# Row maxima of two query blocks taken head by head on VectorE, with the causal mask added there

## The chip, the cores and the metric

The kernel runs on one core of a Trainium2 chip. The metric is device microseconds (us) of one execution; the time of a kernel is the median of several runs. TensorE is PE in the profile, VectorE is DVE, ScalarE is ACT, GpSimd is POOL and SyncE, which issues most DMAs, is SP.

## What is computed

Two layers over 8 batches of 512 tokens of width 128. The change lies in the first step, a causal attention with 16 heads, whose queries and keys are expanded from 8 to 32 columns per head:

```python
q_lr = jnp.einsum('bhtd,hdr->bhtr', q, Wq_lsr)
k_lr = jnp.einsum('bhtd,hdr->bhtr', k, Wk_lsr)
scores = jnp.einsum('bhir,bhjr->bhij', q_lr, k_lr) * scale
scores = jnp.where(causal_mask, jnp.float32(-jnp.inf), scores)
attn = jax.nn.softmax(scores, axis=-1)
y = jnp.einsum('bhij,bhjd->bhid', attn, v)
```

A mixture of experts follows, and then a second layer (a token-mixing scan and a small network). Neither is touched.

## The kernel before

The program has four blocks in a row: setup, attention, experts, second layer. All engines finish one before they start the next. In the attention block a group is 4 heads of one batch, so there are 32 groups (`GROUPS`), numbered t. The scores are computed twice. The first time (`unit1`, lines 593 to 610) is only for the largest score of each query row, the number that the softmax subtracts. The second time (`unit2`) gives transposed scores with that maximum already subtracted; ScalarE takes their exponentials and `pv` multiplies these with the values.

`unit1` works through a group in six units, numbered u, from the list `UNITS1` of (query block, heads, heads in one PSUM bank). Unit 0 is query block 0 with 4 heads in one bank, unit 1 is block 1 with 4 heads in two banks. Units 2 and 3 are block 2 (384 keys), two heads each, and units 4 and 5 are block 3 (512 keys), two heads each, with one head in a bank. PE writes the products of a unit into PSUM, then for each bank a mask product adds -1e30 to the keys that a query must not see: identity times `mask4` (line 608). In the units 2 to 5 that is eight mask products of 128 columns a group. Then one `tensor_reduce` of DVE (line 875) takes the negated maxima of the unit's heads. Two pairs of banks (`A`) alternate: unit u needs the banks that unit u-2 had, so PE waits before it until DVE has taken the maxima of unit u-2 (semaphore `max_taken`, line 601).

The order on PE is written out by hand in `ORDER = "22P122S122S122S122S11"` for each group number q: a 1 is a unit of `unit1` of group q, a 2 is a unit of `unit2` of group q-2, P is `pv` of group q-3, and S are four slots (S0 to S3) for small things. S0 turns the split maxima of group q-1 (`turn_maxima`, line 668), which needs DVE's `split_maxima` (lines 877 to 887: four short instructions after the last maximum of a group). S2 turns the output of group q-3, which DVE then divides (lines 895 and 899). S1 and S3 hold work of the batch that changes with q mod 4: turns of x and of the normalized x (0), the query and key projections (1), the output product in S1 (2), the value projection in S1 and the turn of the result in S3 (3). In the last groups most of S1 and S3 is empty. `unit2` writes into two single banks that ScalarE empties. All small results in the slots share one bank, `C`, and each waits for the reader of the one before.

The order on DVE in a group: `split_maxima` of the group before, maximum of unit 0, statistics of the next x (q mod 4 = 0), maximum of unit 1, then the normalization (0), the copy of V (3) or the addition of the output product (2, line 904), maximum of unit 2, division, maxima of units 3, 4 and 5.

The mask tiles are made once by POOL at the start of the block (lines 538 to 552), between two pieces of its other work. In the groups with q mod 4 = 1 and 2 POOL also splits the next batch's projected queries and keys into bf16 parts (lines 559 to 565).

Of the kernel before, what the change touches and what calls it, by code (L numbers as in the profile page):

```python
# [20 lines left out]
BF16 = mybir.dt.bfloat16  # L21
ALU = mybir.AluOpType
# [3 lines left out]
P = 128  # L26
D = 128
B, T = 8, 512
NB = T // P
H, DH, RANK = 16, 8, 32  # L30
HG = 4
NG = H // HG
NPART = 3
STACK = NPART * NPART * DH
# [7 lines left out]
NEG = -1.0e30  # L42
# [11 lines left out]
def wait(eng, sem, value):  # L54

    if not (isinstance(value, int) and value <= 0):
        eng.wait_ge(sem, value)
# [18 lines left out]
def build(nc, ctx, a, out):  # L76
# [46 lines left out]
    with ExitStack() as c:  # L123
        attention(nc, a, lambda n, s, dt=F32: sb(n, s, dt, c), sem, ps, xT, ident, identb, neghalf,
                  mod[0], col, WqP, WkP, WvT, WoT, gab, Qs, Ks, x_in, x_loaded)
# [227 lines left out]
def attention(nc, a, sb, sem, ps, xT, ident, identb, neghalf, mod, col, WqP, WkP, WvT, WoT, gab, Qs, Ks,  # L353
# [15 lines left out]
    Vg = [sb(f"Vg{p}", [P, NB, HG, 32]) for p in range(2)]  # L369
    mask4 = sb("mask4", [P, HG, P], BF16)  # L370
    maskT = sb("maskT", [P, 2, P], BF16)
    mask_f = sb("mask_f", [P, P])
    nmax = [sb(f"nmax{p}", [P, NB, HG]) for p in range(2)]
    nrest = sb("nrest", [P, NB, HG])
# [21 lines left out]
    init_done, mask_done = sem("init_done"), sem("mask_done")  # L396
# [4 lines left out]
    s1_filled, max_taken, s2_filled, exp_done = sem("s1_filled"), sem("max_taken"), sem("s2_filled"), sem("exp_done")  # L401
# [6 lines left out]
    RING = 2  # L408
# [18 lines left out]
    N1, N2 = len(UNITS1), len(UNITS2)  # L427
# [7 lines left out]
    def s1_banks(u):  # L435
        ib, heads, per = UNITS1[u]
        n = (ib + 1) * P
        banks = A[u % 2][:, 0:len(heads) // per, :]
        return banks[:, :, 0:n * per].rearrange("p k (h n) -> p k h n", h=per)
# [4 lines left out]
    def groups(group):  # L444

        for q in range(GROUPS + LAG):
            group(q)

    def projected(q):

        return q // NG + 1 if q // NG + 1 < B else None
# [11 lines left out]
    with nc.Block() as block:  # L463
# [65 lines left out]
        @block.gpsimd  # L529
        def _(pool):  # L530
            def rstd_of(b):
                pool.wait_ge(stats_chain, 2 * NB * (b + 1))
                pool.tensor_scalar(rstd[:], mv[:, :, 1], EPS, None, ALU.add).then_inc(pool_chain, 1)  # L533
                pool.wait_ge(pool_chain, 2 * b + 1)
                pool.tensor_tensor(rstd[:], rstd[:], neghalf[:], ALU.pow).then_inc(pool_chain, 1)

            rstd_of(0)
            pool.memset(mask_f[:], 0.0).then_inc(mask_done, 1)
            pool.wait_ge(mask_done, 1)
            pool.affine_select(out=mask_f[:], in_=mask_f[:], compare_op=ALU.is_ge, fill=NEG, base=0,  # L540
                               pattern=[[-1, P]], channel_multiplier=1).then_inc(mask_done, 1)
            pool.wait_ge(mask_done, 2)
            for h in range(HG):
                pool.tensor_copy(mask4[:, h, :], mask_f[:]).then_inc(mask_done, 1)
            pool.wait_ge(mask_done, 6)
            pool.memset(mask_f[:], 0.0).then_inc(mask_done, 1)
            pool.wait_ge(mask_done, 7)
            pool.affine_select(out=mask_f[:], in_=mask_f[:], compare_op=ALU.is_ge, fill=NEG, base=0,
                               pattern=[[1, P]], channel_multiplier=-1).then_inc(mask_done, 1)
            pool.wait_ge(mask_done, 8)  # L550
            for h in range(2):
                pool.tensor_copy(maskT[:, h, :], mask_f[:]).then_inc(mask_done, 1)

            def split(b, k):

                n = SPLITS * (2 * b + k)
                pool.wait_ge(full_ready, 2 * b + k + 1)
                wait(pool, parts_stored, 32 * b)
                pool.tensor_copy(part[:, k, 0, :], full[k][:]).then_inc(split_chain, 1)  # L559
                pool.wait_ge(split_chain, n + 1)  # L560
                pool.tensor_tensor(rest[k][:], full[k][:], part[:, k, 0, :], ALU.subtract).then_inc(split_chain, 1)
                pool.wait_ge(split_chain, n + 2)
                pool.tensor_copy(part[:, k, 1, :], rest[k][:]).then_inc(split_chain, 1)
                pool.wait_ge(split_chain, n + 3)
                pool.tensor_tensor(part[:, k, 2, :], rest[k][:], part[:, k, 1, :], ALU.subtract).then_inc(split_chain, 1)

            def spread_v(t):

                b, g = divmod(t, NG)
                pool.wait_ge(v_copied, b + 1)  # L570
                wait(pool, pv_done, t - 1)
                pool.tensor_copy(Vg[g % 2][:, :, :, 0:DH],  # L572
                                 V[b % 2][:, :, g * HG * DH:(g + 1) * HG * DH].rearrange("p n (h d) -> p n h d", h=HG)
                                 ).then_inc(vg_ready, 1)

            def group(q):
                nb, g1 = projected(q), q % NG
                if q >= LAG:
                    spread_v(q - LAG)
                if g1 == 0 and nb:  # L580
                    rstd_of(nb)
                if g1 in (1, 2) and nb:
                    split(nb, g1 - 1)

            for k in range(2):
                split(0, k)
            pool.wait_ge(init_done, INIT)
            groups(group)
# [3 lines left out]
        def _(pe):  # L592
            def unit1(t, u):

                ib, heads, per = UNITS1[u]
                n = (ib + 1) * P
                b, g = divmod(t, NG)
                if u == 0:
                    pe.wait_ge(qk_loaded, LOADS * (t + 1))

                pe.wait_ge(max_taken, N1 * t + (u + 1))
                banks = s1_banks(u)
                for k in range(banks.shape[1]):
                    for j in range(per):
                        h = g * HG + heads[k * per + j]
                        pe.matmul(banks[:, k, j, :], Qs[b % 2][0:STACK, h, ib * P:(ib + 1) * P], Ks[b % 2][0:STACK, h, 0:n],  # L606
                                  start=(j == 0), stop=False, skip_group_check=True)
                    last = pe.matmul(banks[:, k, :, n - P:n], identb[:], mask4[:, 0:per, :],  # L608
                                     start=False, stop=True, skip_group_check=True)
                last.then_inc(s1_filled, 1)  # L610

            def unit2(t, u):
# [82 lines left out]
            def project_v(b):  # L695
                take_c(v_copied, b + 1)
                for n in range(NB):
                    last = pe.matmul(C[:, n * P:(n + 1) * P], hT[:, n * P:(n + 1) * P], WvT[:], start=True, stop=True)
                last.then_inc(v_filled, 1)
# [30 lines left out]
            def group(q):  # L730
                u1 = u2 = slots = 0
                for kind in ORDER:
                    if kind == "1":
                        if q < GROUPS:
                            unit1(q, u1)
                        u1 += 1
                    elif kind == "2":
                        if q >= LAG:
                            unit2(q - LAG, u2)
                        u2 += 1  # L740
                    elif kind == "P":
                        if q - LAG - 1 >= 0:
                            pv(q - LAG - 1)
                    else:
                        slot(q, slots)
                        slots += 1
# [3 lines left out]
            project(0, 0)  # L750
            project(0, 1)
            project_v(0)
            pe.wait_ge(mask_done, 10)
            pe.wait_ge(init_done, INIT)
            groups(group)
            pv(GROUPS - 1)
# [80 lines left out]
        def _(dve):  # L837
# [26 lines left out]
            def unit1(t, u):  # L864
                ib, heads, per = UNITS1[u]
                dve.wait_ge(s1_filled, N1 * t + u + 1)
                banks = s1_banks(u)
                dst = nmax[t % 2][:, ib, heads[0]:heads[-1] + 1]
                if per > 1:
                    dst = dst.rearrange("p (k h) -> p k h", h=per)  # L870
                    if banks.shape[1] == 1:
                        dst, banks = dst[:, 0, :], banks[:, 0, :, :]
                else:
                    banks = banks[:, :, 0, :]
                dve.tensor_reduce(dst, banks, AX_X, ALU.max, negate=True).then_inc(max_taken, 1)  # L875

            def split_maxima(t):
# [1035 lines left out]
```

## Time and profile before

| what | value |
|---|---|
| median of 3 runs | 837.01 us (835.99 to 837.82) |
| the profiled execution's own time | 836.8 us |
| its span in the trace | 835.1 us |
| busy in the span | PE 685.5, DVE 564.5, ACT 427.0, POOL 265.4 us |
| DVE maxima, line 875 | 192 instructions, 196.6 us |
| PE mask products, line 608 | 321 in the trace, 76.3 us |

Busy time of PE is modelled for its ends and matmuls overlap, so what one of them costs is read from the distance between the starts of neighbours. The same holds for short neighbours on DVE.

### The profile page before, as it was taken

To read this page: it belongs to the slowest core of one execution; us is meant where nothing else is said; L and a number is where in the kernel's file an instruction comes from. 1 tells how busy PE (TensorE), PEld (TensorE's weight loads), DVE (VectorE), ACT (ScalarE), POOL (GpSimd) and SP (SyncE) were. 2 spreads that over 40 slices of the span, in tenths; PEclk is the share of its full clock that TensorE was granted. 3 is DMA by queue.
4 is the path that set the end of the run, shared out by engine and by line. 5 is a ranking of instruction groups with operands and counts; after the bars stand their busy time and mean duration, and the time that the engine had idled before them with its cause. 6 is when DMAs were issued, how large, how long until landed. Compare 5 with 4: busy or idle time off the path is not lost. (4 is left out here: it accounts for less than half of the span.)

```text
span 835.1 us, 13193 instructions
## 1 busy us (share of the span) xinstructions
PE 685.5 (82%) x4296; PEld 403.0 (48%) x4327; DVE 564.5 (68%) x1214; ACT 427.0 (51%) x788; POOL 265.4 (32%) x372
## 2 busy tenths in 40 slices
PE   3538999999999999999747779799925678887876
PEld 2324656565656666656437634366612233333332
DVE  3446677777777787877168677566617778888860
ACT  0103666666666766666523312277612346566665
POOL 6413030303030312200054437400045556566440
PEclk9996999999999999999965579999956789999999
DMA  5023122232223221210080001223210000000000
GB/s 117 15 95 109 51 71 94 68 97 72 96 72 97 72 92 57 92 61 14 1 281 1 1 19 52 60 71 80 70 32 14 5 14 25 26 25 26 13 13 26
DMA packets 42605, 47.91 MB, mean 57 GB/s; under 512 B 7008, under 2 KB 35568, under 8 KB 42544
## 3 DMA queue, kind: packets, MB, share of 16 engines
q1 hardware_dynamic: 38000, 42.65, 16.4%
q0 software_dynamic: 2496, 4.42, 1.8%
q8 instruction: 35, 0.57, 0.3%
q10 hardware_dynamic: 2048, 0.05, 0.2%
q14 instruction: 26, 0.21, 0.1%
HBM read 30.83 MB, written 15.88 MB: 56 GB/s over the span
## 5 line engine op out<-in xcount | busy, mean ns | idle before, releaser
L875 DVE TENSOR_REDUCE nmax<-ps 128x4 f32<-128x512 f32 (+2 forms) x192 | 196.6, 1040 | 78.9 <-PE ps L608 45.5
L811 ACT ACTIVATE PR<-ps 128x512 f32<-128x512 f32 x320 | 173.5, 596 | 59.9 <-PE ps L638 28.9
L606 PE MATMUL ps<-Ks,Qs 72*128 72x384 bf16 (+3 forms) x512 | 114.9, 310 | 12.4 <-DMA Ks<-qk_parts 11.7
L628 PE MATMUL ps<-Qs,Ks 75*128 75x512 bf16 (+3 forms) x512 | 112.8, 303 | 1.7
L1675 PE MATMUL ps<-relu,Wc 128*128 128x512 f32 x128 | 67.1, 632 | 14.3 <-ACT relu L1744 13.8
L651 PE MATMUL ps<-PR,Vg 128*32 128x512 f32 (+3 forms) x1024 | 77.0, 442 | 1.9 <-issue 1.9
L608 PE MATMUL ps<-mask,identb 128*128 128x128 bf16 (+1 forms) x321 | 76.3, 238 | 0.0
L606 PEld LDWEIGHTS ps<-Ks,Qs 72*128 72x128 bf16 x512 | 45.0, 101 | 45.5 <-issue 22.7
L1606 POOL DMA_INDIRECT back<-sorted_out,pos_i x32 | 33.7, 1054 | 84.4 <-POOLq L1066 75.9
L628 PEld LDWEIGHTS ps<-Qs,Ks 75*128 75x128 bf16 x512 | 45.7, 99 | 20.5 <-ACT PR L811 2.1
L651 PEld LDWEIGHTS ps<-PR,Vg 128*32 128x32 f32 x1024 | 30.6, 110 | 45.2 <-issue 39.8
L1736 ACT ACTIVATE xnt<-ps,nmean_t,rstd_t 128x128 f32<-128x128 f32 x64 | 24.1, 456 | 49.9 <-POOL nmean_t L1625 49.9
L1744 ACT ACTIVATE relu<-s_mlp,b1p,w1p 128x512 f32<-128x512 f32 x64 | 49.0, 805 | 0.0
L572 POOL COPY Vg<-V 128x128 f32<-128x128 f32 x32 | 9.2, 289 | 116.7 <-PE ps L651 116.7
L792 ACT ACTIVATE yT<-ps 128x512 f32<-128x512 f32 x32 | 19.1, 597 | 52.7 <-PE ps L651 52.7
L1232 PE MATMUL ps<-gu_w,tn 128*128 x80 | 42.6, 616 | 0.0
L1675 PEld LDWEIGHTS ps<-relu,Wc 128*128 128x128 f32 x128 | 21.2, 192 | 42.9 <-ACT relu L1744 35.2
L608 PEld LDWEIGHTS ps<-mask,identb 128*128 128x128 bf16 x352 | 35.5, 101 | 9.0 <-issue 6.9
L1145 POOL DMA_INDIRECT sorted_in<-rows,pos_i x32 | 31.4, 981 | 22.4 <-DVE later L1447 13.0
L559 POOL CAST part<-full 128x512 bf16<-128x512 f32 x16 | 9.8, 612 | 82.8 <-ACT full L782 82.8
L638 PE MATMUL ps<-maskT,identb 128*128 128x256 bf16 x128 | 35.4, 276 | 0.0
L533 POOL TENSOR_SCALAR rstd_a<-mv_a 128x4 f32<-128x4 f32 x8 | 1.8, 229 | 102.8 <-DVE mv_a L848 102.8
(267 smaller groups left out, 1401.8 us busy)
## 6 DMA issues: line engine op xcount, KB each, us to landing
Qs<-qk_parts SPq DMA_DIRECT2D x96, 96.0 KB
Ks<-qk_parts SPq DMA_DIRECT2D x96, 96.0 KB
qk_parts<-part SPq DMA_DIRECT2D x16, 384.0 KB, 2.9
sorted_in<-zeros_m SPq DMA_DIRECT2D x4, 660.0 KB, 8.6
tin<-sorted_in SPq DMA_DIRECT2D x40, 66.0 KB, 2.0
sorted_out<-tout SPq DMA_DIRECT2D x20, 128.0 KB, 1.8
x_in<-in_L_attn_x_dram SPq DMA_DIRECT2D x8, 256.0 KB, 2.8
out_dram<-y_out SPq DMA_DIRECT2D x8, 256.0 KB, 2.3
```

The source lines that it names most:

```text
L606: pe.matmul(banks[:, k, j, :], Qs[b % 2][0:STACK, h, ib * P:(ib + 1) * P], Ks[b % 2][0:STACK, h, 0:n], start=(j == 0), stop=False, skip_gr ...
L608: last = pe.matmul(banks[:, k, :, n - P:n], identb[:], mask4[:, 0:per, :], start=False, stop=True, skip_group_check=True)
L628: pe.matmul(bank[:, at:at + T - jb * P], Ks[b % 2][0:MAX_ROW + NPART, h, jb * P:(jb + 1) * P], Qs[b % 2][0:MAX_ROW + NPART, h, jb * P:T], ...
L638: last = pe.matmul(bank.rearrange("p (k n) -> p k n", k=4)[:, 0:4:3, :], identb[:], maskT[:], start=False, stop=True, skip_group_check=True)
L651: last = pe.matmul(Y[32 * hh:32 * hh + 32, jb * P:T], Vg[odd][:, jb, hh, :], PR[odd][:, hh, at:at + n], start=(jb == 0), stop=(jb == NB - ...
L811: act.activation(dst, src, ACT.Exp).then_inc(exp_done, 1)
L875: dve.tensor_reduce(dst, banks, AX_X, ALU.max, negate=True).then_inc(max_taken, 1)
L1145: pool.indirect_dma_start(sorted_in, bass.IndirectOffsetOnAxis(pos_i[:, n:n + 1], 0), rows[:, n, :], None).then_inc(scattered, 16)
L1232: pe.matmul(TGU[t % AHEAD], tn[t % AHEAD][:], w, start=True, stop=True).then_inc(t_gu, 1)
L1606: pool.indirect_dma_start(back[b % 2][:, n, :], None, sorted_out, bass.IndirectOffsetOnAxis(pos_i[:, NB * b + n:NB * b + n + 1], 0)).then_ ...
L1675: pe.matmul(O2, Wc[:, p, :], r[p % RR][:], start=(p == 0), stop=(p == HP - 1)).then_inc(relu_used, 1)
L1744: act.activation(r[p % RR][:], units[:], ACT.Relu, bias=b1p[:, p:p + 1], scale=w1p[:, p:p + 1]).then_inc(relu_ready, 1)
```

## The change

The units 2 to 5 lose their mask products. DVE replaces their four `tensor_reduce` by eight `tensor_tensor_reduce`, one for each head: it adds a mask row tile from SBUF to the scores from PSUM, negates, writes the sum in bf16 to a tile `masked` that nothing reads, and gives the smallest value as the accumulated result. The mask row is zero but for its last 128 columns. The units 0 and 1 are unchanged.

```diff
+    mask_row = sb("mask_row", [P, T], BF16)
+    masked = sb("masked", [P, 2, HG, T], BF16)
@@ GpSimd, mask tiles
-            pool.wait_ge(mask_done, 6)
+            pool.tensor_copy(mask_row[:, T - P:T], mask_f[:]).then_inc(mask_done, 1)
+            pool.memset(mask_row[:, 0:T - P], 0.0).then_inc(mask_done, 1)
+            pool.wait_ge(mask_done, 8)
@@ TensorE, unit1
-                        pe.matmul(banks[:, k, j, :], Qs[b % 2][0:STACK, h, ib * P:(ib + 1) * P], Ks[b % 2][0:STACK, h, 0:n],
-                                  start=(j == 0), stop=False, skip_group_check=True)
-                    last = pe.matmul(banks[:, k, :, n - P:n], identb[:], mask4[:, 0:per, :],
-                                     start=False, stop=True, skip_group_check=True)
+                        last = pe.matmul(banks[:, k, j, :], Qs[b % 2][0:STACK, h, ib * P:(ib + 1) * P], Ks[b % 2][0:STACK, h, 0:n],
+                                  start=(j == 0), stop=(per == 1), skip_group_check=True)
+                    if per > 1:
+                        last = pe.matmul(banks[:, k, :, n - P:n], identb[:], mask4[:, 0:per, :],
+                                         start=False, stop=True, skip_group_check=True)
@@ TensorE, before the groups
-            pe.wait_ge(mask_done, 10)
+            pe.wait_ge(mask_done, 12)
@@ VectorE, unit1
                 else:
-                    banks = banks[:, :, 0, :]
+                    n = (ib + 1) * P
+                    wait(dve, max_taken, RING + N1 * t)
+                    for k, h in enumerate(heads):
+                        last = dve.tensor_tensor_reduce(masked[:, ib - 2, h, 0:n], banks[:, k, 0, :], mask_row[:, T - n:T], -1.0, -NEG,
+                                                        ALU.add, ALU.min, nmax[t % 2][:, ib, h:h + 1])
+                    last.then_inc(max_taken, 1)
+                    return
                 dve.tensor_reduce(dst, banks, AX_X, ALU.max, negate=True).then_inc(max_taken, 1)
```

## Rows read from the trace of the kernel before

**Rows 1.** Windows of four groups: length, busy of PE, PEld, DVE, ACT, POOL, PEclk, DMA.
```profile
250.17:260.60 10.43, 10.37 (x98) 6.18 (x95) 8.95 (x15) 6.48 (x12) 1.33 (x2) 1.00 0.31 100
260.61:271.27 10.66, 10.60 (x108) 7.27 (x106) 7.89 (x13) 6.97 (x13) 0.29 (x1) 1.00 0.28 91
271.27:282.47 11.20, 10.54 (x105) 6.74 (x102) 9.31 (x24) 7.75 (x14) 1.51 (x3) 1.00 0.18 55
282.47:293.58 11.11, 11.05 (x100) 6.55 (x98) 7.53 (x11) 7.85 (x14) 6.16 (x9) 1.00 0.26 79
```

**Rows 2.** Groups of instructions by form: busy us, mean ns, idle before.
```profile
L608 PE MATMUL ps<-mask,identb 128*128 128x128 bf16 x256 | 57.3, 224 | 0.0
L875 DVE TENSOR_REDUCE nmax<-ps 128x2 f32<-128x1024 f32 x64 | 75.5, 1219 | 18.0 <-PE ps L608 18.0
L875 DVE TENSOR_REDUCE nmax<-ps 128x2 f32<-128x768 f32 x64 | 60.5, 948 | 7.7 <-PE ps L608 7.7
L875 DVE TENSOR_REDUCE nmax<-ps 128x4 f32<-128x512 f32 x32 | 22.0, 688 | 33.4 <-remote 33.4
```

**Rows 3.** Timeline of PE, start us and us, units 4 and 5 of one group.
```profile
267.39 0.22 PE L608 MATMUL ps<-mask,identb 128*128 128x128 bf16 x1
267.45 0.38 PE L606 MATMUL ps<-Ks,Qs 72*128 72x512 bf16 x1
...
267.73 0.38 PE L606 MATMUL ps<-Ks,Qs 72*128 72x512 bf16 x1
```

**Rows 4.** Timeline of DVE in the group from 250.17.
```profile
253.99 0.75 DVE L904 SCALAR_TENSOR_TENSOR xT<-ps,mod,xT 128x512 f32<-128x512 f32 x1 [0.30 <-PE ps L709]
...
256.05 0.94 DVE L875 TENSOR_REDUCE nmax<-ps 128x2 f32<-128x768 f32 x1
257.21 2.35 DVE L875 TENSOR_REDUCE nmax<-ps 128x2 f32<-128x1024 f32 x2 [0.22 <-PE ps L608]
```

**Rows 5.** Timeline of PE's weight loads in the same group, first load of unit 5.
```profile
257.05 0.10 PEld L606 LDWEIGHTS ps<-Ks,Qs 72*128 72x128 bf16 x1 [0.21 <-DVE nmax L875]
```

**Rows 6.** Timeline of DVE, maximum of unit 3 in the groups from 260.61 and 271.27.
```profile
266.33 0.95 DVE L875 TENSOR_REDUCE nmax<-ps 128x2 f32<-128x768 f32 x1
...
277.67 0.95 DVE L875 TENSOR_REDUCE nmax<-ps 128x2 f32<-128x768 f32 x1
```

**Rows 7.** Timeline of PE in the group from 271.27, slot 3 and unit 5.
```profile
277.90 0.63 PE L665 MATMUL ps<-ident,xn 128*128 128x128 f32 x4 [0.60 <-DVE yn L899]
...
278.92 0.38 PE L606 MATMUL ps<-Ks,Qs 72*128 72x512 bf16 x1
```

**Rows 8.** Timeline of DVE across the end of the group from 282.47.
```profile
290.24 2.35 DVE L875 TENSOR_REDUCE nmax<-ps 128x2 f32<-128x1024 f32 x2 [1.08 <-PE ps L608]
...
292.83 0.63 DVE L883 TENSOR_TENSOR nrest<-nmax,npart 128x16 f32<-128x16 f32 x1
...
293.70 1.01 DVE L887 TENSOR_TENSOR npart<-nrest,npart 128x16 bf16<-128x16 f32 x1
```

**Rows 9.** Timeline of PE there, slot 0 of the next group.
```profile
294.77 0.40 PE L665 MATMUL ps<-identb,npart 128*128 128x128 bf16 x4
```

**Rows 10.** Timeline of DVE before the groups: four short instructions in a row.
```profile
28.04 0.38 DVE L848 BATCH_NORM_AGGREGATE mv_a<-stats_a 128x2 f32<-128x6 f32 x4
```

**Rows 11.** One line's instructions: ns min, median and max.
```profile
L848 DVE BATCH_NORM_AGGREGATE mv_a<-stats_a x32: 146/148/183, 28.0 to 317.1; 128x2 f32<-128x6 f32 x32
```

**Rows 12.** Groups by form, elsewhere in the kernel: two inputs, one in PSUM.
```profile
L1460 DVE SCALAR_TENSOR_TENSOR hid<-sil,ps 128x512 f32<-128x512 f32 x16 | 11.0, 687 | 0.8
L1828 DVE TENSOR_TENSOR_SCAN mx<-tdB,ps 128x512 f32<-128x512 f32 x8 | 9.8, 1222 | 18.2 <-PE ps L1670 18.2
```

**Rows 13.** Timeline of PE and DVE in the first groups and in a late one.
```profile
73.83 0.61 PE L665 MATMUL ps<-identb,npart 128*128 128x128 bf16 x4 [1.76 <-DVE npart L887]
...
362.65 0.26 DVE L895 RECIPROCAL rec<-ps 128x16 f32<-128x16 f32 x1 [0.31 <-PE ps L665]
```

**Rows 14.** Window inside group 2, columns as in the first group of rows.
```profile
78.00:82.00 4.00, 4.00 (x20) 2.35 (x19) 1.69 (x2) 2.32 (x4) 0.00 (x0) 0.50 0.40 127
```

**Rows 15.** Timeline of POOL after the mask tiles are made.
```profile
36.15 0.61 POOL L559 CAST part<-full 128x512 bf16<-128x512 f32 x1 [3.29 <-ACT full L782]
```

More of the change, by code:

```diff
@@ L544, in _ @@
                 pool.tensor_copy(mask4[:, h, :], mask_f[:]).then_inc(mask_done, 1)
-            pool.wait_ge(mask_done, 6)
+            pool.tensor_copy(mask_row[:, T - P:T], mask_f[:]).then_inc(mask_done, 1)
+            pool.memset(mask_row[:, 0:T - P], 0.0).then_inc(mask_done, 1)
+            pool.wait_ge(mask_done, 8)
             pool.memset(mask_f[:], 0.0).then_inc(mask_done, 1)
-            pool.wait_ge(mask_done, 7)
+            pool.wait_ge(mask_done, 9)
             pool.affine_select(out=mask_f[:], in_=mask_f[:], compare_op=ALU.is_ge, fill=NEG, base=0,
                                pattern=[[1, P]], channel_multiplier=-1).then_inc(mask_done, 1)
-            pool.wait_ge(mask_done, 8)
+            pool.wait_ge(mask_done, 10)
             for h in range(2):
```

## The prediction

> **What bounds the kernel now.** I read the profile's busy shares first: PE is busiest, and in the slices that hold the attention it is at 9 tenths or more. Then windows over four neighbouring groups, one of each kind [rows 1]. I call them by their start: D (250.17, q mod 4 = 2), A (260.61, 3), B (271.27, 0), C (282.47, 1). They take 43.40 us together. PE is busy nearly all of A, C and D and lacks 0.66 us in B; DVE is busy 7.5 to 9.3 us of each. So PE sets the pace and DVE has 2 to 3.6 us to spare. But DVE's spare time lies at the start of a group, behind the maximum of unit 0. At the end of a group PE waits for it closely, and that is where the change puts more work. So shares don't decide this; the timeline around units 3 to 5 does.
>
> The weak points: in D the maximum of unit 3 ends at 256.99 [rows 4] and PE loads the weights of unit 5 at 257.05, having waited for it [rows 5]. In B slot 3 waits 0.60 us for the division, which stands behind the maximum of unit 2 on DVE [rows 7]. After C the split of the maxima ends at 294.71 [rows 8], and slot 0 starts at 294.77 [rows 9].
>
> **What PE saves.** A mask product of 128 columns reads 224 ns [rows 2], but the next matmul starts 0.06 us behind it [rows 3]. That is its price: 0.12 us for each of units 2 to 5, 0.48 us a group, 15.4 us in 32 groups if PE were bound everywhere. At half clock, as in group 2 [rows 14], the price doubles.
>
> **What DVE pays.** A reduction takes 688 ns for 512 elements and 1219 ns for 1024 [rows 2]: 1.037 ns an element and 0.157 us fixed. Two of 1024 in a row take 2.35 us [rows 4], so the second adds 1.13 us: behind a neighbour only 0.07 us is fixed. An instruction with two inputs, one of them in PSUM, takes 687 ns for 512 elements [rows 12], the same. So a pair of 384 costs 0.468 + 0.555 = 1.02 us where one reduction of 768 took 0.948: 0.075 us more in each of units 2 and 3. Four of 512 cost 3 x 0.601 + 0.688 = 2.49 us where two reductions took 2.355: 0.135 us more. To that comes what each of the eight pays for giving the accumulated value; call it c. The trace of before has no such instruction. The bounds: below, c = 0, since the reductions also give a small result and pay nothing extra. Above, 0.21 us, a short instruction that runs alone (the four of the split stand about 0.21 us apart where nothing disturbs them; compare 148 ns for one of [rows 11] plus a gap). I take 0.077 us: four short instructions in a row take 0.38 us [rows 10], one alone 0.148 [rows 11], so one more behind a neighbour costs (0.38 - 0.148) / 3. Something has to write the value after the last element, and this is the nearest row to that. Nothing excludes a gain of the kernel if c is small.
>
> The Trainium skill, "VectorE: DVE Perf Modes", section "Two Vector instructions with no wait between them", states that an operation that also writes out its accumulator is two instructions, the main one and an accumulator read. By that rule c isn't zero; it gives no price, and no row of before shows one. The same page's section on the errata gives 120 + FD cycles for a source in PSUM, at 0.96 GHz an estimate of 0.658 us for 512 elements; the trace has 0.60 behind a neighbour. Taken for the whole instruction it would make c 0.057 and the total, by the sum below, +1.2 us.
>
> **The sum, group by group.** A shift is how much later than now a point of PE comes (negative: earlier), counted inside the group.
> - A: PE would reach unit 5 at 267.73 [rows 3] less 0.36 (units 2 to 4) = 267.37. DVE ends unit 3 now at 267.28 [rows 6]; two dearer pairs make it 267.43 + 4c, and PE starts 0.06 behind: 267.49 + 4c. Unit 5 itself loses 0.12. Shift -0.36 + 4c.
> - B: the statistics and the normalization keep DVE busy ahead of unit 2, so PE's gain in units 2 and 3 only makes slot 3's wait longer. Unit 3's maximum ends at 278.62 [rows 6], then 278.77 + 4c, unit 5 at 278.83 + 4c instead of 278.92 [rows 7]. Shift -0.21 + 4c.
> - C: its maxima have slack before unit 5, but slot 0 of the next group hangs on the split. The maximum of unit 4 starts at 290.24 for want of scores [rows 8], so 0.36 earlier, and the four take 0.135 + 4c more. Shift of slot 0: -0.22 + 4c.
> - D: the chain starts with the addition at 253.99, which waits for the output product [rows 4] and isn't moved. From there DVE has no gap until unit 3 is done. Unit 5 comes 0.15 + 4c later and is 0.12 shorter. Shift +0.03 + 4c.
>
> A batch shifts by -0.76 + 16c, with c = 0.077 by +0.47 us. Groups 3 to 27 are 6.25 batches: +2.9 us. In the last four groups of `unit1` DVE waits 0.31 us for slot 2 before the division [rows 13], which takes in unit 2's extra; what is left is 0.075 + 2c - 0.12, about +0.1 each, three times: +0.3 us. Group 0 and group 1 hang on DVE too (slot 0 waits 1.76 us for the split [rows 13]): followed in the same way their slots shift by about 0.05 + 8c and 0.06 + 8c, together +1.3 us. Group 2 runs at half clock and is bound by PE: -8 x 0.11 = -0.9 us. Total +3.6 us.
>
> **What costs nothing.** The two more POOL instructions for the mask row (about 0.25 and 0.2 us, by their neighbours) fall before a 3.29 us gap of POOL [rows 15], and PE waits for the first loads long after that. The added DVE wait asks for the maxima of the group before, all done when unit 2 comes up; behind it queue units 2 to 5 and the split, and none of them is held. The loads and the transfer of the maxima are issued most of a group before their use, so a shift of a few tenths is covered. Taking away a PE wait in front of a bank isn't part of the change: the count in `max_taken` stays.
>
> **Rivals.**
> 1. The accumulated value is nearly free (c up to 0.03). For it: the reductions' small result is. At c = 0 the batches give -4.8 us and the ends -0.9: 831 us; at 0.03 it is 835 us. This is the faster side. It decides at c = 0.033 (-0.2%), and the sum is zero at about 0.047.
> 2. The value is written by something that doesn't overlap its neighbours, c = 0.12 to 0.21. Each 0.01 us of c costs about 1.2 us (6.25 x 16 + 20 times), so 846 to 857 us. For it: short instructions with a wait between them do stand 0.2 us apart. Against it: here no wait lies between. POOL's split could do the same in C alone, since small DVE instructions stretch from 0.17 to 0.63 and 1.01 us beside it [rows 8]; eight groups of C and 0.5 us would be 4 us.
> 3. The instruction runs at half rate, as the scan does: 1222 ns for 512 elements with one input in PSUM [rows 12]. Then a group's DVE work grows by 4 x 0.53 + 4 x 0.40 = 3.7 us over a mean of 8.4 [rows 1], DVE bounds every group at about 12.4 us where the mean is 10.85, and the time is about 885 us. A scan feeds each result into the next element, though, and a minimum needs only a comparison.
> 4. PE's saving counts in full, because the waits at unit 5 dissolve in idle time elsewhere: -15 us, 822 us. Against it speak the waits of [rows 5, 7].
>
> **How the numbers follow.** Forecast (c from 0.04 to 0.12, 836 to 846 us) 0.54; rival 1 0.22; rival 2 0.16; rival 3 0.03; rival 4 0.05. The profiled execution took 836.8 us, 0.2 below the median of 837.0, so I predict 836.8 + 3.6 + 0.2 = 840.6 us. The low end 831.5 takes in nearly all of rival 1, the high end 851 half of rival 2; what is left outside is about 0.18. A measurement here can tell 0.2% (1.7 us) from no change. Faster is rivals 1 and 4 with hardly any of the forecast: 0.27. Same is the forecast's part with c from 0.04 to 0.061: 0.16. Slower is the rest, 0.57.
>
> **What would show it.** In the changed kernel's trace: matmuls of 512 columns 0.22 apart in units 4 and 5, and 256 fewer mask products. Starts of the new instructions 0.60 + c apart (0.68) for 512 elements. Unit 5 in D waiting for the maximum of unit 3 by about 0.7 us, and in A by 0.4. Slot 0 after C still right behind the split. The batch at 43.9 us instead of 43.40. If the starts are 0.60 apart, rival 1 holds; if the batch grows although they are 0.60 apart, the tracking of the chains is wrong. If DVE has hardly any idle time left in a group, rival 2 or 3 holds. Wrong would be, above all, the size of c, since sixteen of it stand in each batch.

## The result and the profile after

| | before | changed |
|---|---|---|
| median of 6 runs | 837.35 us | 831.70 us (830.30 to 833.39) |
| ratio to before | | 0.9931, 95% interval 0.9916 to 0.9945 |
| span of the profiled execution | 835.1 us | 830.9 us |
| DVE busy in it | 564.5 us | 569.2 us |
| PE busy in it | 685.5 us | 679.0 us |

The change makes the kernel 0.7% faster (about 5.8 us). The forecast was 840.6 us, slower by 0.4%. So the sign was wrong; the time lies at the low end, just inside the range, and is that of the first rival.

The new instruction shows in the changed kernel's groups of instructions by form (busy us, mean ns, idle before):

```profile
L882 DVE CUSTOM_DVE_ANT_0 masked<-ps,mask_row 128x512 bf16<-128x512 f32 x128 | 80.7, 687 | 10.2 <-PE ps L610 10.2
L882 DVE CUSTOM_DVE_ANT_0 masked<-ps,mask_row 128x384 bf16<-128x384 f32 x128 | 65.6, 550 | 6.2 <-PE ps L610 6.1
L882 DVE DVE_READ_ACCUMULATOR2_ANT nmax<- 128x1 f32 x256 | 21.1, 83 | 0.0
```

It is two instructions: the main one, 687 ns for 512 elements as I had it from [rows 12], and a read of the accumulator of 83 ns. DVE's timeline at the end of kind D (start us, us) says what the read costs (two of the four new instructions):

```profile
253.09 0.69 DVE L882 CUSTOM_DVE_ANT_0 masked<-ps,mask_row 128x512 bf16<-128x512 f32 x1
253.70 0.08 DVE L882 DVE_READ_ACCUMULATOR2_ANT nmax<- 128x1 f32 x1
253.70 0.69 DVE L882 CUSTOM_DVE_ANT_0 masked<-ps,mask_row 128x512 bf16<-128x512 f32 x1
254.31 0.08 DVE L882 DVE_READ_ACCUMULATOR2_ANT nmax<- 128x1 f32 x1
```

The main instructions start 0.61 us apart, and the read stands beside the start of the next one. So c, measured against my 0.60, is 0.01 us and not 0.077. All 21.1 us of reads are DVE busy time that costs the time almost nothing.

Windows over the same four kinds of groups (D, A, B, C), with the columns of [rows 1]:

```profile
246.27:256.66 10.39, 10.14 (x91) 5.70 (x88) 8.63 (x27) 6.48 (x12) 1.67 (x3) 1.00 0.28 91
256.66:266.99 10.33, 10.33 (x102) 6.71 (x98) 8.06 (x25) 6.97 (x13) 0.30 (x1) 1.00 0.34 101
266.99:278.03 11.04, 10.12 (x98) 6.20 (x94) 9.66 (x37) 7.73 (x14) 1.51 (x3) 1.00 0.20 60
278.03:288.79 10.76, 10.76 (x93) 6.07 (x90) 7.71 (x24) 7.83 (x14) 5.89 (x8) 1.00 0.26 81
sum 42.52, PE 41.34 PEld 24.69 DVE 34.07 ACT 29.01 POOL 9.37; mean PE 10.34 PEld 6.17 DVE 8.52 ACT 7.25 POOL 2.34
```

The batch fell from 43.40 to 42.52 us, that is 0.88 us for 32 mask products that would have given 1.92. Where the rest went is in the weight loads and matmuls of PE, unit 5 in D and slot 3 in B:

```profile
253.22 0.11 PEld L610 LDWEIGHTS ps<-Ks,Qs 72*128 72x128 bf16 x2 [0.74 <-DVE nmax L882]
```

```profile
273.70 0.63 PE L670 MATMUL ps<-ident,xn 128*128 128x128 f32 x4 [0.81 <-DVE yn L910]
```

Unit 5 in D now waits 0.74 us where it waited 0.21 [rows 5], and slot 3 in B 0.81 instead of 0.60 [rows 7]. Unit 5 waits for DVE's chain through units 2 and 3, slot 3 for the one through the normalization and unit 2.

### The profile page after: what moved, and what is told of

Its sections match the earlier page's. It is cut to its first block and busy times, and to the rows that moved or that the text cites. A ratio compares the mean times of both kernels' runs of the same rounds, so it can differ in the third digit from the quotient of the medians.

```text
span 830.9 us, 13226 instructions
## 1 busy us (share of the span) xinstructions
PE 679.0 (82%) x4071; PEld 387.0 (47%) x4071; DVE 569.2 (68%) x1598; ACT 426.9 (51%) x788; POOL 266.6 (32%) x374
## 5 line engine op out<-in xcount | busy, mean ns | idle before, releaser
L882 DVE CUSTOM_DVE_ANT_0 masked<-ps,mask_row 128x384 bf16<-128x384 f32 (+1 forms) x256 | 145.5, 618 | 16.4 <-PE ps L610 16.3
L610 PE MATMUL ps<-Ks,Qs 72*128 72x384 bf16 (+3 forms) x512 | 106.8, 312 | 15.5 <-DMA Ks<-qk_parts 12.8
L886 DVE TENSOR_REDUCE nmax<-ps 128x4 f32<-128x512 f32 x64 | 61.1, 954 | 51.4 <-PE ps L613 51.4
L610 PEld LDWEIGHTS ps<-Ks,Qs 72*128 72x128 bf16 x512 | 43.1, 101 | 51.4 <-issue 27.6
L633 PEld LDWEIGHTS ps<-Qs,Ks 75*128 75x128 bf16 x512 | 47.5, 98 | 25.3 <-ACT PR L816 3.6
L1487 DVE SCALAR_TENSOR_TENSOR tsil<-tth,ps 128x256 f32<-128x256 f32 x40 | 16.8, 421 | 24.2 <-ACT tth L1348 24.2
```

The source lines that it names most:

```text
L610: last = pe.matmul(banks[:, k, j, :], Qs[b % 2][0:STACK, h, ib * P:(ib + 1) * P], Ks[b % 2][0:STACK, h, 0:n], start=(j == 0), stop=(per == ...
L633: pe.matmul(bank[:, at:at + T - jb * P], Ks[b % 2][0:MAX_ROW + NPART, h, jb * P:(jb + 1) * P], Qs[b % 2][0:MAX_ROW + NPART, h, jb * P:T], ...
L882: last = dve.tensor_tensor_reduce(masked[:, ib - 2, h, 0:n], banks[:, k, 0, :], mask_row[:, T - n:T], -1.0, -NEG, ALU.add, ALU.min, nmax[t ...
```

## The experiments

Ratios are to the kernel before, with 95% intervals. Edits are shown against the changed kernel unless said otherwise; "..." stands for arguments left out. "A batch" is the length of the same four groups in the profiled execution. The table gives each of them from slot 0 to slot 0, read from the starts of slot 0 on PE (us; rounding moves a sum by 0.01):

| kernel | D | A | B | C | batch |
|---|---|---|---|---|---|
| before | 10.31 | 10.66 | 11.20 | 11.24 | 43.41 |
| changed | 10.39 | 10.33 | 11.04 | 10.77 | 42.52 |
| PE's half | 10.25 | 10.31 | 10.96 | 10.76 | 42.28 |
| DVE's half | 10.44 | 10.67 | 11.28 | 11.26 | 43.65 |
| plain reductions | 10.34 | 10.30 | 11.01 | 10.76 | 42.41 |
| price paid | 10.57 | 10.54 | 11.27 | 11.28 | 43.65 |
| block 3 alone | 10.19 | 10.43 | 10.95 | 11.24 | 42.81 |
| block 2 alone | 10.51 | 10.57 | 11.29 | 11.01 | 43.38 |
| all six units | 10.17 | 10.11 | 11.07 | 10.55 | 41.90 |
| mixed | 10.04 | 10.10 | 10.98 | 10.55 | 41.67 |
| POOL's split moved | 10.39 | 10.32 | 11.05 | 10.76 | 42.52 |

**PE's half alone.**

```diff
-                    for k, h in enumerate(heads):
-                        last = dve.tensor_tensor_reduce(...)
+                    banks = banks[:, :, 0, :]
```

> PE's half of the change alone: the eight mask products of the units 2 to 5 are gone, DVE keeps its four reductions. The mask is so left out of the maxima of the blocks 2 and 3, and the scores are scaled down by 0.001 so that the row sums stay finite; instructions and shapes are otherwise the same. Theory (the chain of DVE before unit 5 and before slot 0 limits what PE can cash in): the groups shift by -0.48 (A), -0.24 (B), -0.48 (C, its split not being in the way), -0.12 (D), that is -1.3 us a batch, -8.3 us in 6.25 batches and about -1.5 us at the ends: 827.5 us. Rival (PE's saving counts in full, since the waits dissolve elsewhere): 256 products x 0.06 us = -15 us, 822 us.

Measured 829.0 us, ratio 0.9907 (0.9875 to 0.9938), a batch 42.28 us. Even with no added work on DVE PE cashes in 1.13 us a batch of its 1.92, 7.8 us in all. C gains all of its 0.48 us, D only 0.06 and B 0.24, where the old chains of DVE hold the rest back. A gains 0.35, not the 0.48 expected. There slot 2 starts 3.5 us after slot 0 with the mask products of unit 2 (3.51 in the kernel before) and without them (3.49 here, 3.50 in the changed kernel), each time with its first weight load 0.11 to 0.12 us behind the end of DVE's copy of V out of bank `C`: what unit 2 saves in A is lost there. The rival that counts all of PE's saving (-15 us) is out.

**DVE's half alone.**

```diff
-                                  start=(j == 0), stop=(per == 1), skip_group_check=True)
-                    if per > 1:
-                        last = pe.matmul(banks[:, k, :, n - P:n], identb[:], mask4[:, 0:per, :], ...)
+                                  start=(j == 0), stop=False, skip_group_check=True)
+                    last = pe.matmul(banks[:, k, :, n - P:n], identb[:], mask4[:, 0:per, :], ...)
```

> DVE's half alone: the mask products stay, and the eight new instructions add the mask a second time. Theory with the accumulated value nearly free (c = 0.01 us): unit 5 moves by +0.19 in B and D, slot 0 after C by +0.2, A has slack; +0.6 us a batch and about +0.5 at the front: +4 us, 841 us. Rival (the value costs 0.077 us each, as I forecast): +0.46 for each of these points and A as well, +1.7 us a batch: +11 us, 848 us.

Measured 840.6 us, ratio 1.0030 (1.0008 to 1.0051), a batch 43.65 us: +2.5 us. That is closer to the 4 us of a cheap read than to the 11 of a dear one, and less than both. D grew by 0.13 and B by 0.08, where 0.19 was foreseen for each; C grew by 0.02 instead of 0.2, for a reason that the block experiments show. The two halves add up to -1.13 + 0.24 = -0.89 us a batch, which is what the whole change gives, and they add up in each of the four kinds to within 0.02 us.

**Plain reductions head by head.**

```diff
-                        last = dve.tensor_tensor_reduce(masked[:, ib - 2, h, 0:n], banks[:, k, 0, :], mask_row[:, T - n:T], ...)
+                        last = dve.tensor_reduce(nmax[t % 2][:, ib, h:h + 1], banks[:, k, 0, :], AX_X, ALU.max, negate=True)
```

> The changed kernel, but each of the eight instructions a plain reduction of one head, with no second input, no output tile and no accumulated value. The mask is left out of the maxima of the blocks 2 and 3, scores scaled down by 0.001 as in the first run. It measures what mask row, output and accumulator cost beyond reading the scores head by head. Theory (c = 0.01): starts 0.60 apart instead of 0.61, batch shorter by at most 0.16 us, 830.5 us, hardly to be told from the changed kernel. Rival (the new instruction is dear somewhere that I don't see, for instance beside POOL): 2 us or more faster than the changed kernel.

Measured 830.45 us, ratio 0.9923 (0.9905 to 0.9941), the changed kernel's own ratio within the interval, and a batch 42.41 us. Four reductions of 512 elements in DVE's timeline:

```profile
252.41 2.47 DVE L882 TENSOR_REDUCE nmax<-ps 128x1 f32<-128x512 f32 x4
```

One alone takes 0.688 us [rows 2], so they start (2.47 - 0.688) / 3 = 0.594 us apart. Against 0.61 in the changed kernel, mask row, bf16 output and accumulator read together cost 0.016 us a head, and a batch is 0.11 us shorter. What the change adds to DVE is the split into heads, hardly the masking.

**The price that I forecast, paid.**

```diff
                         last = dve.tensor_tensor_reduce(...)
+                        last = dve.tensor_copy(tick[:, ib - 2, h:h + 1], ident[:, h:h + 1])
```

> The changed kernel with one short copy (one element a partition) behind each new instruction, so that each costs what I forecast, 0.06 to 0.08 us more. Theory (my chains were right and only c was wrong): 0.07 us x 122 = +8.5 us against the changed kernel, 840 us, slower than before; unit 5 in D waits 0.5 us more than in the changed kernel. Rival (the chains were wrong too, PE or the slack at the start of a group takes it in): +0 to +3 us, 832 to 835 us. As DVE work alone it is 8 x 0.07 x 32 = 18 us, the upper end if DVE bound everything.

Measured 841.0 us, ratio 1.0038 (1.0020 to 1.0057), by the ratios 9 us slower than the changed kernel, a batch 43.65 us. The timeline of DVE, units of kind D, and PE's load for unit 5 there:

```profile
259.44 0.68 DVE L883 CUSTOM_DVE_ANT_0 masked<-ps,mask_row 128x512 bf16<-128x512 f32 x1
260.05 0.08 DVE L883 DVE_READ_ACCUMULATOR2_ANT nmax<- 128x1 f32 x1
260.05 0.15 DVE L885 COPY tick<-ident 128x1 f32<-128x1 f32 x1
260.11 0.68 DVE L883 CUSTOM_DVE_ANT_0 masked<-ps,mask_row 128x512 bf16<-128x512 f32 x1
```

```profile
259.58 0.11 PEld L611 LDWEIGHTS ps<-Ks,Qs 72*128 72x128 bf16 x2 [0.99 <-DVE tick L885]
```

The copy of one element is as long as the short instruction that I had priced with (149 ns busy), and it moves the next one by 0.06 us: 0.67 us apart, c = 0.07. With it the kernel takes what I forecast for c = 0.077, 841.0 against 840.6 us, and a change that is a gain becomes a loss. The wait of unit 5 in D grew by 0.25 us, half of what I expected. From the changed kernel, D grew by 0.18, A by 0.21 and B by 0.23 us, near the 0.24 to 0.28 of four times c; C grew by 0.51. From the kernel before, that is +0.26 (D), -0.12 (A) and +0.07 (B), and the prediction's shifts give +0.31, -0.08 and +0.07 at c = 0.07: its three chains through DVE's maxima hold at the price it took. C comes out too (+0.04 against +0.06), but by luck, as the next experiments show.

**One query block at a time.** Where this condition holds, the mask product stays on PE, and DVE keeps its old reduction.

```diff
-                    if per > 1:
+                    if ib != 3:
```

> The new instructions for query block 3 alone (units 4 and 5); block 2 keeps its mask products and its reductions. Theory (PE's gain is cashed in where DVE isn't needed before unit 5; block 2 puts its cost in front of unit 5 of two groups in four): A -0.24, B -0.24, C -0.24, D -0.12, that is -0.84 us a batch, nearly all of what the whole change gives (-0.89 us a batch in its trace), for half of the masks: 832 us. Rival (each mask product taken away counts the same): half of the change's gain, 834.5 us.

Measured 834.3 us, ratio 0.9955 (0.9942 to 0.9968), a batch 42.81 us. The other block alone (`ib != 2`):

> The new instructions for query block 2 alone (units 2 and 3); block 3 keeps its mask products. Theory: A and C gain 0.24, B loses 0.1, D loses 0.19: -0.2 us a batch, -1.2 us in all, 836 us. Rival (each mask product counts the same): half of the change's gain, 834.5 us.

Measured 837.2 us, ratio 0.9990 (0.9978 to 1.0002), a batch 43.38 us: no difference that can be told. Block 3 gives 3.2 us by the medians and block 2 nothing on its own, though both save the same 128 products. In the trace they give -0.60 and -0.03 us a batch, less than the -0.84 and -0.2 that I worked out. So the order is as expected, but the claim that block 3 alone gives nearly all is wrong. D, A and B came out as worked out for block 3 alone (-0.12, -0.23, -0.25); C, where -0.24 was expected, gave nothing. For block 2 alone it is A that fell short (-0.09 for -0.24, unit 2's half of it being lost at slot 2 as said above). In D, A and B the two blocks' shifts add up to those of the whole change to within 0.02 us. In C they don't: 0 and -0.23, together -0.47.

C's missing gain is POOL's doing. PE's slot 0, DVE's last instruction of the split and POOL's last of its own split, block 3 alone:

```profile
292.56 0.40 PE L670 MATMUL ps<-identb,npart 128*128 128x128 bf16 x4 [0.21 <-DVE npart L900]
```

```profile
291.49 1.01 DVE L900 TENSOR_TENSOR npart<-nrest,npart 128x16 bf16<-128x16 f32 x1
```

```profile
291.30 1.17 POOL L569 TENSOR_TENSOR part<-rest,part 128x512 bf16<-128x512 f32 x1
```

POOL ends at 292.47, DVE at 292.50, and slot 0 starts at 292.56. The split took 2.03 us. It is the same in the kernel before (2.09 us), with DVE's half (1.92) and with the price paid (1.93): there POOL's end sets C's length, 11.24 to 11.28 us in all four, though in one PE saves work and in two DVE pays more. In the other seven traces the last of the four instructions isn't held (the account below shows how).

**All six units, and a mixed version.**

```diff
-    masked = sb("masked", [P, 2, HG, T], BF16)
+    masked = sb("masked", [P, NB, HG, T], BF16)
@@ VectorE, unit1, for every unit; the mask products of the units 0 and 1 go too
+                    for i, h in enumerate(heads):
+                        last = dve.tensor_tensor_reduce(masked[:, ib, h, 0:n], banks[:, i // per, i % per, :], mask_row[:, T - n:T], ...)
```

> All six units head by head with the mask added on DVE, no mask products at all. PE saves 0.22 us more in unit 0 (one product of 512 columns) and 0.22 in unit 1 (two of 256), where DVE has 0.8 us idle before each. DVE pays about 0.2 us in unit 0 and 0.17 in unit 1. Theory: A, C and D each shift by another -0.43; B doesn't, since there statistics and normalization follow these units on DVE and slot 3 waits for them: -1.3 us a batch, -8 us, and about -2.5 at both ends: 821 us. Rival (DVE, then at 9 us of 10.2 a group, becomes the bound): 830 us or more.

Measured 827.75 us, ratio 0.9865 (0.9847 to 0.9882), a batch 41.90 us, -0.62 against the changed kernel where I expected -1.3. Neither theory nor rival named what takes half of it. D, A and C gained 0.22 us each, not 0.43, and B nothing, as expected. The timeline of PE's weight loads in a group of kind A shows what stops them:

```profile
258.13 0.63 PEld L703 LDWEIGHTS ps<-WvT,hT 128*128 128x128 f32 x5 [0.34 <-ACT nmT L792]
```

Slot 1 needs bank `C`, and ScalarE still copies the turned maxima out of it. What unit 1 saves lies between slot 0 and slot 1 and ends in that wait. In D and C slot 1 starts 1.55 us after slot 0, with the mask products of unit 1 (in the changed kernel 1.56 and 1.55) and without them, so it is lost there as well.

The mixed version does the same for all units except block 2 where t is even (kinds B and D), which keeps mask products and the old reductions. The new instructions on DVE stand under this condition; where it is false, the mask products stay on PE:

```diff
+                if not (ib == 2 and t % 2 == 0):
```

> As the one before, but in the groups with even number, the kinds B and D, block 2 keeps its mask products and reductions, since there DVE's chain before unit 5 is the bound. Theory: D then isn't held by the dearer units 2 and 3 and shifts by another -0.1, B by another -0.05 to -0.1: 820 us, 1 us less than the one before. Rival (that chain isn't the bound once the group is shorter in front): the same time or slower, 821 to 823 us, since PE does four more products in half of the groups.

Measured 824.7 us, ratio 0.9847 (0.9834 to 0.9860), a batch 41.67 us. D went from 10.17 to 10.04 and B from 11.07 to 10.98 us, both as expected: in these two kinds four mask products on PE are cheaper than two dearer pairs on DVE. The times are 6.7 and 4.7 us above the 821 and 820 expected, and the intervals of the last two overlap, so that the mixed version is the faster of them rests on the traces. Both are faster than the changed kernel.

**POOL's split moved.**

```diff
                 n = SPLITS * (2 * b + k)
+                if b and k:
+                    for i in range(2):
+                        pool.wait_ge(pad_done, 2 * (b - 1) + i)
+                        pool.memset(pad[:], 0.0).then_inc(pad_done, 1)
```

> The changed kernel with two short memsets on POOL ahead of the second split of queries and keys, which moves that split 0.4 to 0.5 us later against DVE's four short instructions at the end of kind C. In the changed kernel these four take 1.16 us, in the kernel before 2.09 (0.81 undisturbed). Theory (POOL's work stretches them, and by how much is a matter of phase, which is the part of C's gain that I didn't foresee): with the shift they take 2 us or more, slot 0 after C comes about 1 us later in six groups: +6 us, 838 us. Rival (POOL has nothing to do with it): no change, 831 to 832 us.

Measured 831.6 us, ratio 0.9933 (0.9908 to 0.9957): no change, the rival's time but not for its reason. Timelines of DVE, POOL and PE at the end of kind C:

```profile
289.04 0.63 DVE L898 CAST npart<-nmax 128x16 bf16<-128x16 f32 x1
...
289.91 0.47 DVE L902 CAST npart<-nrest 128x16 bf16<-128x16 f32 x1
290.42 0.17 DVE L904 TENSOR_TENSOR npart<-nrest,npart 128x16 bf16<-128x16 f32 x1
```

```profile
288.48 1.16 POOL L571 TENSOR_TENSOR rest<-full,part 128x512 f32<-128x512 f32 x1
289.70 0.65 POOL L573 CAST part<-rest 128x512 bf16<-128x512 f32 x1
```

```profile
290.76 0.38 PE L676 MATMUL ps<-identb,npart 128*128 128x128 bf16 x4
```

The two casts of DVE end at 289.67 and 290.38 us, a few hundredths behind POOL's instructions (289.64 and 290.35). So POOL does stretch them, but the four took 1.55 us, not the 2 that I expected, and ended at 290.59, 0.17 us before slot 0. The slack took it in. What the shift didn't bring back is the long form, in which POOL's last instruction holds the last of the four; that this form costs C its gain is what the trace of block 3 alone shows.

## Why the prediction was wrong

- **The size of c.** This is the step that failed. I took the cost of one more short instruction from [rows 10, 11], 0.077 us. It is 0.01. There is indeed one more short instruction, as the Trainium skill has it ("VectorE: DVE Perf Modes", section "Two Vector instructions with no wait between them"), and the trace agrees, 256 reads of 83 ns. It takes next to no place of its own before the next start, while a copy of one element in the same spot takes 0.06 us. The estimate of 0.658 us for 512 elements, from the errata table on that page of the Trainium skill, is above the 0.61 from start to start and below the 0.687 of the row. The bounds had the true c in them; the choice between them set the sign.
- **What a DVE instruction costs otherwise.** 1.037 ns an element, 0.157 us alone and 0.07 behind a neighbour: right (0.687 us busy, 0.61 apart).
- **The chains.** With c = 0.01 the prediction's shifts are -0.32 (A), -0.17 (B), -0.18 (C), +0.07 (D). Measured, A came to -0.33 and B to -0.16. C and D are counted from slot 0 to slot 0, from these rows of PE in the kernel before and [rows 9]:

```profile
251.36 0.40 PE L665 MATMUL ps<-identb,npart 128*128 128x128 bf16 x4
...
261.67 0.38 PE L665 MATMUL ps<-identb,npart 128*128 128x128 bf16 x4
...
283.53 0.38 PE L665 MATMUL ps<-identb,npart 128*128 128x128 bf16 x4
```

  and these in the changed kernel:

```profile
247.33 0.38 PE L670 MATMUL ps<-identb,npart 128*128 128x128 bf16 x4
...
257.72 0.38 PE L670 MATMUL ps<-identb,npart 128*128 128x128 bf16 x4
...
279.09 0.38 PE L670 MATMUL ps<-identb,npart 128*128 128x128 bf16 x4
...
289.86 0.38 PE L670 MATMUL ps<-identb,npart 128*128 128x128 bf16 x4
```

  D went from 10.31 to 10.39 us, +0.08. C went from 11.24 to 10.77, -0.47 instead of -0.18.
- **C, the second step that failed.** I kept the split at its 2.09 us [rows 8] and let slot 0 hang on it. In the changed kernel it took 1.16 us:

```profile
288.13 0.23 DVE L892 CAST npart<-nmax 128x16 bf16<-128x16 f32 x1
288.39 0.18 DVE L894 TENSOR_TENSOR nrest<-nmax,npart 128x16 f32<-128x16 f32 x1
288.61 0.47 DVE L896 CAST npart<-nrest 128x16 bf16<-128x16 f32 x1
289.11 0.18 DVE L898 TENSOR_TENSOR npart<-nrest,npart 128x16 bf16<-128x16 f32 x1
```

  It ended at 289.29, 0.57 us before slot 0, and C gained PE's whole 0.47 us, as with PE's half alone. How long the four are depends on where they meet POOL's instructions. These are POOL's in the kernel before, beside [rows 8], and in the changed kernel:

```profile
292.82 0.61 POOL L563 CAST part<-rest 128x512 bf16<-128x512 f32 x1
293.51 1.17 POOL L565 TENSOR_TENSOR part<-rest,part 128x512 bf16<-128x512 f32 x1
```

```profile
288.40 0.65 POOL L567 CAST part<-rest 128x512 bf16<-128x512 f32 x1
289.13 1.18 POOL L569 TENSOR_TENSOR part<-rest,part 128x512 bf16<-128x512 f32 x1
```

  Before, DVE's second starts at 292.83, 0.01 us behind POOL's cast, and its fourth at 293.70, inside POOL's last instruction; both last until 0.03 us behind POOL's end. In the changed kernel the second (288.39) and the fourth (289.11) start 0.01 and 0.02 us ahead of POOL's and take 0.18 us; only the first and the third are held. So the prediction's step from "unit 4 starts earlier" to "slot 0 comes earlier by as much" was wrong in kind: in the kernel before, slot 0 after C hung on POOL. In six batches the 0.29 us are 6 x 0.29 = 1.7 us. That the changed kernel meets POOL in the short form was not to be had from the prediction's rows; it is luck.
- **The sum again.** With c = 0.01 the prediction's own slope of 122 times c gives 3.6 - 122 x 0.067 = -4.6 us, with C's 1.7 us -6.3. The attention's last division comes 6.49 us earlier (408.79 against 415.28). The ratio says -5.8, and the profiled span is only 4.2 us shorter: 2.3 us were lost behind that division, in code that is unchanged. Such a difference stands between executions of the same code: from the last division to the end it took 419.8 us in the kernel before and 422.1 in the changed one, and between 419.7 and 421.9 us in the nine experiments (419.7 in the last, the changed kernel but for two memsets). One difference between the two executions is PE's granted clock. Both have 1.00 up to the last division; behind it the changed kernel's fell to 0.50 (1.2 of 2.4 GHz) sooner. Its windows 0.2 and 3.2 us behind the division, then the one 2.7 us behind it in the kernel before:

```profile
409.00:412.00 3.00, 2.00 (x6) 0.71 (x6) 0.08 (x1) 0.60 (x1) 0.00 (x0) 0.85 0.02 5
412.00:415.00 3.00, 1.23 (x5) 0.71 (x4) 0.75 (x1) 1.15 (x2) 1.72 (x5) 0.50 0.17 37
```

```profile
418.00:421.00 3.00, 0.87 (x5) 0.42 (x4) 1.07 (x3) 1.15 (x2) 1.71 (x5) 1.00 0.16 42
```

  How much of the 2.3 us the clock cost stays open.
- **The front.** The first two slots 0 came later, in direction as foreseen but by more: 63.34 became 63.97, of which 0.3 is the loads' own, and 73.83 became 75.15, where the prediction's slopes give 0.13 and 0.27 us at c = 0.01. The third came earlier, 88.46 for 89.11, which is again the -0.6 of these terms together; that they agree in sum is partly luck, since the granted clock around the first two differs between the two executions (0.50 and 1.00 in the window 60:64).
- **PE's part and the rivals.** A mask product was worth 0.06 us. Four products of 512 columns with no mask between take 1.03 us, and one takes 0.38, so they run 0.22 us apart:

```profile
263.13 1.03 PE L610 MATMUL ps<-Ks,Qs 72*128 72x512 bf16 x4
```

  DVE's time to spare was 1.5 to 3.6 us a group by [rows 1], not 2 to 3.6; nothing was worked out from it. Rival 1 was the case. Rivals 2 and 3 are out by the 0.61 us, rival 4 by the first experiment. Rival 2's remark that POOL's split could stretch further in C came out the other way round.

## What to carry to other kernels

When work moves to an engine that has idle time on average, follow the one chain at the end of each period through which the other engine waits for it: here four small prices stood in each group's chain, sixteen in a batch, and 0.06 us apiece, with what they did to C's split, decided between 6 us gained and 3 us lost. Where such a price is unknown and is multiplied like this, the sign of the forecast is no better than the guess. When one point is held by a third engine, as slot 0 after C was by POOL, no saving of the other two there moves it; so look behind the instruction that a wait names for what made that instruction long. Saved time on the leading engine counts only up to the next wait, so look between each pair of waits for what is saved there, and convert only the places where the other engine isn't needed next, as the mixed version did.

## What the hardware showed that I had not expected

- The read of DVE's accumulator (83 ns) costs its engine 0.01 us between two main instructions, and at most 0.016 with mask row and bf16 output, while a copy of one element (149 ns) costs 0.06.
- The four short instructions of the split, 0.17 us each undisturbed, meet POOL's casts and tensor_tensor of 128x512 in this case as all or nothing. In the eleven traces 154 of them are stretched (0.21 to 1.15 us): each starts 0.01 us or more behind the start of a POOL instruction and ends 0.02 to 0.04 us behind its end. Another 140 start from 0.03 us ahead of a POOL instruction to 0.01 us behind its start, and keep their 0.17 to 0.18 us. So a few hundredths of a microsecond of phase decide between 0.17 and 1.01 us.
